# Second to sixth weight unit one place later in the output parts of a fused attention and expert kernel

## The chip, the cores and the metric

The kernel runs on one core of one Trainium2 chip. The metric is the device time of one execution in microseconds (us), the median over the runs. TensorE (PE) multiplies, VectorE (DVE), ScalarE (ACT) and GpSimd (POOL) work elementwise, SyncE (SP) issues DMAs; ACT and POOL issue DMAs too. Sixteen DMA engines move the data of all queues.

## The reference

```python
x = x + attn(cond(x, itok_B_0_7, cond_w), Wq, bq, Wk, bk, Wv, bv, Wo)
x = x + ffn(cond2(x, itok_B_1_198, cond2_w), Wr, br, W1, W2)

cond:  einsum('bct,bcd->bdt', x, weights[subject])      # x is (32, 64, 512)
attn:  q = h @ Wq.T + bq; k, v the same; 16 heads of 128, 4 key/value heads
       sq, sk = elu(q) + 1, elu(k) + 1
       kv = einsum('bhsd,bhse->bhde', sk, v)
       out = einsum('bhsd,bhde->bhse', sq, kv) / (sq . sum_s sk + 1e-6) @ Wo.T
ffn:   16 blocks of 128, the 4 with the highest router value of each token
       y = sum over those blocks of gelu(x @ W1_block.T) @ W2_block.T
```

## The kernel before

The 32 batch rows are worked in NG = 4 groups g of 8 (512 tokens), each in NP = 4 pairs p of 128 tokens. All products are in fp16, each operand split in a high and a low half: ACT writes the high half (an `ACTIVATE` copy), DVE or POOL the low half (value minus high half), and PE takes three matmuls for a product (`product`, line 1426 is where each is recorded). Each engine has a program of its own, in the order written out by hand, and semaphores tie them together.

Of each group the kernel does a wide part and then a second one. The wide part (`wide_part`) makes the 16 query heads (`wide`), and behind them `heads(g, n)` for 16 rows of attention output. ACT reads a query head from PSUM into e and u (`q_read`), DVE and ACT make sq of it. Each attention row n is normalised by DVE (`normalise`), copied by ACT (`att_high(g, n)`, line 756), its low half made by DVE (`att_low`, line 1099), and turned by SP with a DMA transpose into mids (`turn`, line 380). Three row buffers are used in turn: two in att and one in xres, so `att_high(g, n)` waits for the transpose of row n - 3.

The second part, here the output part, is the rest of `body(g)` for g = 0, 1, 2. It holds the last rows of attention (11 to 15), the output projection of group g (`output(g, p, c)`, PE into Q, reading mids), and the keys and values of group g + 1: `project(g + 1, p, 0)` makes K in PSUM bank F[0], `project(g + 1, p, 1)` V in F[1]; DVE adds the bias (`k_bias` line 1042, `v_bias` line 1051), ACT exponentiates (`k_expo`, line 709), DVE takes the maximum (`k_max`, line 1057), ACT and POOL split (`k_high` line 719, `v_high` line 724, POOL lines 575 and 577). Then `kv_product(g + 1, p, n)` for n = 0 to 3 makes sk times v, again in F[0] for even n and F[1] for odd, and ACT and DVE read it out (`kvprod_high` line 732, `kvprod_low` line 1064). On PE an output product of twelve matmuls stands between most kv products. A bank is written again only when DVE has counted its last reading in `f_read`.

Into this part the preparation of the expert weights W1 and W2 is laid, in 16 units of 128 x 1024 numbers: units 0 to 5 in body(0), 6 to 11 in body(1), 12 to 15 in body(2). `v = units(g)` lists them, v[0] to v[5]. All use one pair of buffers, stage (which is e) and split (which is u), free in this part:

- `fetch(v)` (ACT queue, line 765) loads 512 KB into e; it waits until the low half of the unit before is made (`st_lo`).
- `split_high(v)` (ACT, line 772) writes the high half to u; it waits for the fetch (`st_in`) and for the store of the unit before (`st_out`).
- `split_low(v)` (DVE, line 1216) writes the low half.
- `keep(v)` (ACT queue, line 777) stores 512 KB to ws_dram and then issues the next fetch:

```python
def keep(v):
    act.wait_ge(st_lo, v + 1)
    act.dma_start(ws_d[v, :, :, :], split.rearrange("p a k n -> p a (k n)")).then_inc(st_out, 16)
    if v + 1 in units(v // 6):
        fetch(v + 1)
```

`wide_part(g + 1)` on ACT begins with `act.wait_ge(st_out, 16 * units(g)[-1] + 16)`: e and u are taken back for the query heads once the last unit is stored. Meanwhile SP loads and stores residual rows, and in body(0) it fills xg_dram with zeros (`fill`). POOL scatters rows with indirect DMAs in body(1) and body(2) (line 587).

In body(2), which has four units, the steps of v[4] and v[5] are left out (`if len(v) > 4`).

Of the kernel before, what the change touches and what calls it, by code (L numbers as in the profile page):

```python
# [66 lines left out]
def adaln_attn_ffn(nc, x_d, i1_d, i2_d, cw_d, cw2_d, wq_d, wk_d, wv_d, wo_d, bq_d, bk_d, bv_d,  # L67
                   wr_d, br_d, w1_d, w2_d, x1_d, mask_d, out_d):
    ctx = ExitStack()
    with ctx:  # L70
# [577 lines left out]
        def _(act):  # L648
# [54 lines left out]
            def k_expo(g, p, f, order=STEADY):  # L703
                act.wait_ge(f_read, f + read(order, "k", p))
                if g or p:
                    act.wait_ge(sk_lo, g * NP + p)
                if g >= 2 and p == 0:
                    act.wait_ge(scat[0], 64 * (g - 1))
                nc.scalar.activation(kf, ku[:], ACT.Exp, bias=negone[:]).then_inc(k_exp, 1)
# [64 lines left out]
# [6 lines that stand above are left out]
# [54 lines left out]
            def body(g, f):  # L834
                wide_part(g)
                v = units(g)
                cond_high(g + 1, 0)
                cond_high(g + 1, 1)
                fetch(v[0])
                att_high(g, 10)  # L840
                att_high(g, 11)
                cond_high(g + 1, 2)
                att_high(g, 12)
                cond_high(g + 1, 3)
                split_high(v[0])
                att_high(g, 13)
                k_expo(g + 1, 0, f)
                keep(v[0])
                att_high(g, 14)
                k_high(g + 1, 0)  # L850
                v_high(g + 1, 0, f)
                att_high(g, 15)
                k_expo(g + 1, 1, f)
                k_high(g + 1, 1)
                split_high(v[1])
                v_high(g + 1, 1, f)
                keep(v[1])
                kvprod_high(g + 1, 0, n1=3)
                split_high(v[2])
                kvprod_high(g + 1, 0, n0=3)  # L860
                keep(v[2])
                k_expo(g + 1, 2, f)
                k_high(g + 1, 2)
                v_high(g + 1, 2, f)
                kvprod_high(g + 1, 1, n1=1)
                split_high(v[3])
                kvprod_high(g + 1, 1, n0=1, n1=2)
                keep(v[3])
                kvprod_high(g + 1, 1, n0=2)
                if len(v) > 4:  # L870
                    split_high(v[4])
                k_expo(g + 1, 3, f)
                k_high(g + 1, 3)
                if len(v) > 4:
                    keep(v[4])
                v_high(g + 1, 3, f)
                kvprod_high(g + 1, 2, n1=2)
                if len(v) > 4:
                    split_high(v[5])
                kvprod_high(g + 1, 2, n0=2)  # L880
                if len(v) > 4:
                    keep(v[5])
                kvprod_high(g + 1, 3)

            def last_body(g):
                load_w2(0)
# [106 lines left out]
        def _(dve):  # L993
# [253 lines left out]
            def body(g):  # L1247
                wide_part(g)
                v = units(g)
                cond_low(g + 1, 0)  # L1250
                cond_low(g + 1, 1)
                att_low(g, 10)
                normalise(g, 11)
                att_low(g, 11)
                normalise(g, 12)
                cond_low(g + 1, 2)
                att_low(g, 12)
                normalise(g, 13)
                cond_low(g + 1, 3)
                split_low(v[0])  # L1260
                k_bias(g + 1, 0)
                att_low(g, 13)
                normalise(g, 14)
                k_max(g + 1, 0)
                v_bias(g + 1, 0)
                att_low(g, 14)
                normalise(g, 15)
                k_bias(g + 1, 1)
                att_low(g, 15)
                k_max(g + 1, 1)  # L1270
                add_res(g, 0)
                split_low(v[1])
                v_bias(g + 1, 1)
                kvprod_low(g + 1, 0, n1=3)
                split_low(v[2])
                kvprod_low(g + 1, 0, n0=3)
                add_res(g, 1)
                k_bias(g + 1, 2)
                k_max(g + 1, 2)
                v_bias(g + 1, 2)  # L1280
                kvprod_low(g + 1, 1, n1=1)
                split_low(v[3])
                kvprod_low(g + 1, 1, n0=1)
                add_res(g, 2)
                if len(v) > 4:
                    split_low(v[4])
                k_bias(g + 1, 3)
                k_max(g + 1, 3)
                v_bias(g + 1, 3)
                kvprod_low(g + 1, 2, n1=2)  # L1290
                if len(v) > 4:
                    split_low(v[5])
                kvprod_low(g + 1, 2, n0=2)
                kvprod_low(g + 1, 3)
                add_res(g, 3)

# [515 lines left out]
```

## Time and profile before

| | us |
|---|---|
| median of 3 runs | 807.68 |
| lowest, highest | 802.81, 816.16 |
| the profiled execution | 805.84 |
| its span | 804.1 |
| PE busy in it | 725.0 (90%) |
| DVE busy | 438.5 (55%) |
| ACT busy | 345.1 (43%) |
| POOL busy | 211.0 (26%) |

The span is the time from the first to the last instruction of the profiled execution. A busy share of PE is no bound by itself; what counts is which wait ends last in a stage. The three output parts lie at about 113 to 180, 252 to 320 and 392 to 461 us.

### The profile page before, as it was taken

What the parts mean: (1) busy time and instruction counts of PE and PEld (TensorE: products, weight loads), DVE (VectorE), ACT (ScalarE), POOL (GpSimd) and SP (SyncE); (2) the same over time, 40 slices, a digit from 0 to 9 for tenths busy, and PEclk for the clock granted to TensorE, in tenths of its full rate; (3) what the DMA queues carried; (4) which work ended last, traced back from release to release, by engine and by line L of the source; (5) the groups of instructions that cost most, each with busy time, mean ns of one, the idle gap of its engine ahead of it and who ended that gap; (6) DMA issues with size and microseconds to landing.
All of it is one profiled execution on the core that took longest, in us unless ns stands there. A gap on an engine that the chain in (4) does not pass through costs nothing.

```text
span 804.1 us, 14130 instructions
## 1 busy us (share of the span) xinstructions
PE 725.0 (90%) x5105; PEld 385.3 (48%) x5105; DVE 438.5 (55%) x903; ACT 345.1 (43%) x602; POOL 211.0 (26%) x228
## 2 busy tenths in 40 slices
PE   7999999999889999988999998879977997889990
PEld 3445554445455444545544444435654453445540
DVE  3689966335877534587753248952132333454632
ACT  4579753237545323755532275522223343342100
POOL 3330222113146211214621130441000004326272
PEclk9999999999999999999999999999999998999996
DMA  6657999944369743536993086998899979988774
GB/s 203 251 171 288 241 232 285 317 167 107 71 136 242 203 146 107 116 62 169 180 232 121 28 227 119 165 285 210 136 219 262 229 184 251 225 253 275 263 213 153
DMA packets 209208, 155.67 MB, mean 194 GB/s; under 512 B 159732, under 2 KB 163828, under 8 KB 209140
## 3 DMA queue, kind: packets, MB, share of 16 engines
q1 hardware_dynamic: 185732, 97.04, 51.7%
q0 software_dynamic: 9600, 31.46, 12.4%
q10 hardware_dynamic: 13808, 26.25, 10.6%
q8 instruction: 43, 0.70, 0.4%
q14 instruction: 25, 0.20, 0.1%
HBM read 56.15 MB, written 61.87 MB: 147 GB/s over the span
## 4 chain that ended last, share of the span: by engine, by line
PE 61%; DVE 13%; DMA 8%; issue 6%; ACT 4%; SPq 4%; POOL 2%; another core or an unknown queue 1%; ACTq 0%; POOLq 0%
PE Q L1426 35%; PE F L1426 14%; PE M L1426 11%; DMA mids<-xres 3%; DVE sq L1076 2%; DVE e L1071 2%; ACT u L740 1%; DMA kvf<-sk 1%; POOL mids L631 1%; SPq L513 1%; DVE att L1099 1%; DMA x_dram<-xres 1%; PE Q L1649 1%; DVE att L1090 1%
## 5 line engine op out<-in xcount | busy, mean ns | idle before, releaser
L1426 PE MATMUL Q<-hT,wa 128*128 128x512 f16 x960 | 228.3, 389 | 0.0
L1426 PE MATMUL Q<-wb,mids 128*128 128x512 f16 x768 | 177.8, 381 | 6.0 <-issue 3.9
L1426 PEld LDWEIGHTS Q<-hT,wa 128*128 128x128 f16 x960 | 91.2, 100 | 104.0 <-issue 13.2
L1426 PEld LDWEIGHTS Q<-wb,mids 128*128 128x128 f16 x768 | 71.6, 98 | 88.6 <-issue 6.8
L1426 PE MATMUL F<-wkv,hT 128*128 128x512 f16 x384 | 86.5, 379 | 0.4 <-issue 0.4
L569 POOL TENSOR_TENSOR xs<-xin,xs 128x512 f16<-128x512 f32 x28 | 33.1, 1181 | 175.2 <-ACT cws L676 175.2
L739 ACT ACTIVATE e<-Q,bq 128x512 f32<-128x512 f32 x64 | 43.9, 687 | 74.5 <-PE Q L1426 44.8
L1426 PE MATMUL M<-kv,sq 128*128 128x129 f16 x768 | 55.8, 223 | 21.6 <-DVE sq L1076 18.2
L1071 DVE SCALAR_TENSOR_TENSOR e<-e,u 128x512 f32<-128x512 f32 x64 | 45.6, 712 | 51.0 <-ACT u L740 47.0
L1426 PEld LDWEIGHTS M<-kv,sq 128*128 128x128 f16 x768 | 49.1, 99 | 40.3 <-DVE sq L1076 21.6
L631 POOL DMA_INDIRECT mids<-y_dram,slot x40 | 39.6, 990 | 109.2 <-DMA y_dram<-vs 97.9
L1426 PEld LDWEIGHTS F<-wkv,hT 128*128 128x128 f16 x384 | 36.9, 98 | 43.9 <-issue 0.9
L575 POOL TENSOR_TENSOR sk<-kvf,sk 128x512 f16<-128x512 f32 x16 | 20.1, 1258 | 141.8 <-ACT sk L719 141.8
L1064 DVE TENSOR_TENSOR kv<-F,kv 128x258 f16<-128x258 f32 x48 | 19.6, 425 | 65.4 <-ACT kv L732 65.4
L746 ACT ACTIVATE sq<-e 128x512 f16<-128x512 f32 x64 | 49.7, 776 | 1.1 <-issue 1.1
L1076 DVE TENSOR_TENSOR sq<-e,sq 128x512 f16<-128x512 f32 x64 | 47.8, 747 | 0.0
L1090 DVE TENSOR_TENSOR att<-M,rden 128x512 f32<-128x512 f32 x64 | 44.2, 691 | 2.2
L732 ACT ACTIVATE kv<-F 128x258 f16<-128x258 f32 x48 | 17.4, 382 | 64.3 <-PE F L1426 63.3
L740 ACT ACTIVATE u<-Q,bq 128x512 f32<-128x512 f32 x64 | 43.6, 681 | 0.0
L587 POOL DMA_INDIRECT xg_dram<-kvf,slot x24 | 26.7, 1113 | 57.8 <-DVE slot L1203 41.7
L756 ACT ACTIVATE att<-att 128x512 f16<-128x512 f32 x43 | 26.7, 621 | 34.2 <-DVE att L1090 13.2
L1426 PE MATMUL Q<-wkv,wb 128*128 128x512 f16 x128 | 39.4, 379 | 0.0
(173 smaller groups left out, 987.2 us busy)
## 6 DMA issues: line engine op xcount, KB each, us to landing
xg_dram<-rows SPq DMA_DIRECT2D x64, 256.0 KB, 3.4
e<-in_w_dram ACTq DMA_DIRECT2D x16, 512.0 KB
ws_dram<-u ACTq DMA_DIRECT2D x16, 512.0 KB, 3.0
y_dram<-sk SPq DMA_DIRECT2D x32, 256.0 KB
y_dram<-vs SPq DMA_DIRECT2D x32, 256.0 KB, 3.2
xin<-in_x_dram SPq DMA_DIRECT2D x16, 256.0 KB, 3.0
mids<-in_wq_dram SPq DMA_DIRECT2D x4, 1024.0 KB, 9.2
mids<-in_wo_dram SPq DMA_DIRECT2D x4, 1024.0 KB, 5.3
```

What stands on the lines that cost most here:

```text
L569: pool.tensor_tensor(xs[:, s, 1, :], x1k[p] if (layer, g) == (1, GS) else xin[:, s, :], xs[:, s, 0, :], ALU.subtract)
L575: pool.tensor_tensor(sk[:, s, 1, :], kf, sk[:, s, 0, :], ALU.subtract).then_inc(sk_lo, 1)
L587: pool.indirect_dma_start(xg_d, bass.IndirectOffsetOnAxis(ap=slot[:, m, k:k + 1], axis=0), turned_rows[p], None).then_inc(scat[p], 16)
L631: pool.indirect_dma_start(cb[c][k], None, y_d[0:2048 * (m // NP + 2), :], bass.IndirectOffsetOnAxis(ap=slot[:, m, k:k + 1], axis=0)).then_ ...
L739: nc.scalar.activation(e[:, s, :], Q[s][:], ACT.Exp, bias=bq[:, h:h + 1], scale=1.0 / WS)
L740: nc.scalar.activation(u[:, s, :], Q[s][:], ACT.Identity, bias=bq1[:, h:h + 1], scale=1.0 / WS).then_inc(q_free[s], 1)
L746: nc.scalar.activation(sq[:, (h // GQ) % 2, 0, :, h % GQ // 2, :, h % 2], e[:, h % 2, :].rearrange("p (b s) -> p b s", b=GB), ACT.Copy).th ...
L756: nc.scalar.activation(att16s[m % 3][:, 0, :, :], att[:, s, :, :], ACT.Copy).then_inc(att_hi, 1)
L1071: nc.vector.scalar_tensor_tensor(out=e[:, s, :], in0=e[:, s, :], scalar=1.0, in1=u[:, s, :], op0=ALU.min, op1=ALU.max).then_inc(e_ready, 1)
L1076: nc.vector.tensor_tensor(sq[:, (h // GQ) % 2, 1, :, h % GQ // 2, :, h % 2], e[:, h % 2, :].rearrange("p (b s) -> p b s", b=GB), sq[:, (h ...
L1090: nc.vector.tensor_tensor(att[:, n % 2, :, :].rearrange("p (b a) d -> p a b d", a=2), Mq[:, :, 0:2 * DV].rearrange("p a (b d) -> p a b d", ...
L1426: last = nc.tensor.matmul(out, lhs(a), rhs(b), start=(k == 0 and q == 0), stop=(k == n - 1 and q == len(PASSES) - 1))
```

## The change

Only the order of steps on ACT and DVE within the output part changes; PE, POOL and SP have the same programs, and the same instructions run. The first unit is still fetched and split where it was, but its `keep`, and with it the fetch of the second unit, moves from behind `k_expo(g + 1, 0)` to behind `att_high(g, 15)`. The second unit is split behind the first kv copy of p = 0 (before: ahead of `v_high` of p = 1), the third behind `k_expo` of p = 2 (before: behind the third kv copy of p = 0), the fourth behind the third kv copy of p = 1 (before: the first), the fifth behind `k_high` of p = 3 and ahead of its `v_high` (before: ahead of its `k_expo`), the sixth behind the third kv copy of p = 2 (before: the second). Each `keep` moves accordingly. On DVE the `split_low` steps stand at the matching places; those of the third and fifth unit now stand ahead of `v_bias` of p = 2 and p = 3.

```diff
@@ -845,42 +845,43 @@ (ACT, body)
                 split_high(v[0])
                 att_high(g, 13)
                 k_expo(g + 1, 0, f)
-                keep(v[0])
                 att_high(g, 14)
                 k_high(g + 1, 0)
                 v_high(g + 1, 0, f)
                 att_high(g, 15)
+                keep(v[0])
                 k_expo(g + 1, 1, f)
                 k_high(g + 1, 1)
+                v_high(g + 1, 1, f)
+                kvprod_high(g + 1, 0, n1=1)
                 split_high(v[1])
-                v_high(g + 1, 1, f)
+                kvprod_high(g + 1, 0, n0=1, n1=2)
                 keep(v[1])
-                kvprod_high(g + 1, 0, n1=3)
+                kvprod_high(g + 1, 0, n0=2)
+                k_expo(g + 1, 2, f)
                 split_high(v[2])
-                kvprod_high(g + 1, 0, n0=3)
+                k_high(g + 1, 2)
                 keep(v[2])
-                k_expo(g + 1, 2, f)
-                k_high(g + 1, 2)
                 v_high(g + 1, 2, f)
-                kvprod_high(g + 1, 1, n1=1)
+                kvprod_high(g + 1, 1, n1=3)
                 split_high(v[3])
-                kvprod_high(g + 1, 1, n0=1, n1=2)
+                kvprod_high(g + 1, 1, n0=3)
                 keep(v[3])
-                kvprod_high(g + 1, 1, n0=2)
-                if len(v) > 4:
-                    split_high(v[4])
                 k_expo(g + 1, 3, f)
                 k_high(g + 1, 3)
                 if len(v) > 4:
+                    split_high(v[4])
+                v_high(g + 1, 3, f)
+                if len(v) > 4:
                     keep(v[4])
-                v_high(g + 1, 3, f)
-                kvprod_high(g + 1, 2, n1=2)
+                kvprod_high(g + 1, 2, n1=3)
                 if len(v) > 4:
                     split_high(v[5])
-                kvprod_high(g + 1, 2, n0=2)
+                kvprod_high(g + 1, 2, n0=3)
+                kvprod_high(g + 1, 3, n1=1)
                 if len(v) > 4:
                     keep(v[5])
-                kvprod_high(g + 1, 3)
+                kvprod_high(g + 1, 3, n0=1)
@@ -1269,28 +1270,28 @@ (DVE, body)
                 att_low(g, 15)
                 k_max(g + 1, 1)
                 add_res(g, 0)
+                v_bias(g + 1, 1)
+                kvprod_low(g + 1, 0, n1=1)
                 split_low(v[1])
-                v_bias(g + 1, 1)
-                kvprod_low(g + 1, 0, n1=3)
-                split_low(v[2])
-                kvprod_low(g + 1, 0, n0=3)
+                kvprod_low(g + 1, 0, n0=1)
                 add_res(g, 1)
                 k_bias(g + 1, 2)
                 k_max(g + 1, 2)
+                split_low(v[2])
                 v_bias(g + 1, 2)
-                kvprod_low(g + 1, 1, n1=1)
+                kvprod_low(g + 1, 1, n1=3)
                 split_low(v[3])
-                kvprod_low(g + 1, 1, n0=1)
+                kvprod_low(g + 1, 1, n0=3)
                 add_res(g, 2)
+                k_bias(g + 1, 3)
+                k_max(g + 1, 3)
                 if len(v) > 4:
                     split_low(v[4])
-                k_bias(g + 1, 3)
-                k_max(g + 1, 3)
                 v_bias(g + 1, 3)
-                kvprod_low(g + 1, 2, n1=2)
+                kvprod_low(g + 1, 2, n1=3)
                 if len(v) > 4:
                     split_low(v[5])
-                kvprod_low(g + 1, 2, n0=2)
+                kvprod_low(g + 1, 2, n0=3)
                 kvprod_low(g + 1, 3)
                 add_res(g, 3)
```

## Rows read from the trace of the kernel before

**Rows 1.** The page: its head, and the chain's shares by engine

```profile
span 804.1 us, 14130 instructions
...
PE 61%; DVE 13%; DMA 8%; issue 6%; ACT 4%; SPq 4%; POOL 2%; another core or an unknown queue 1%; ACTq 0%; POOLq 0%
```

**Rows 2.** Windows, the three output parts: busy us (instructions), clock, DMA share, GB/s

```profile
112.80:180.10 67.30, 67.26 (x408) 32.36 (x408) 32.29 (x58) 22.89 (x39) 9.53 (x8) 1.00 0.88 255
252.50:319.70 67.20, 67.20 (x411) 32.31 (x408) 31.42 (x55) 22.69 (x39) 14.51 (x14) 1.00 0.60 173
392.20:461.50 69.30, 67.42 (x411) 32.22 (x408) 29.25 (x53) 20.39 (x38) 14.06 (x14) 1.00 0.58 139
```

**Rows 3.** Timelines of PE, SP and ACT's queue, third part: start, us, engine, what

```profile
405.26 2.75 PE L1426 MATMUL F<-wkv,hT 128*128 128x512 f16 x12
409.89 2.77 PE L1426 MATMUL Q<-wb,mids 128*128 128x512 f16 x12 [1.89 <-DMA mids<-xres]
...
399.75 3.40 SPq L380 DMA_TRANSPOSE mids<-xres  x1
...
403.67 0.34 ACTq L777 DMA_DIRECT2D ws_dram<-u  x1
```

**Rows 4.** DMA queues in 407 to 410 (two rows) and 411 to 414 us

```profile
q10 hardware_dynamic: 286, 0.82, 89.5%
q1 hardware_dynamic: 493, 0.12, 17.9%
...
q1 hardware_dynamic: 2716, 0.68, 120.5%
```

**Rows 5.** Timeline of ACT and its queue, second part

```profile
298.59 0.39 ACT L732 ACTIVATE kv<-F 128x258 f16<-128x258 f32 x1 [2.76 <-PE F L1426]
...
306.09 0.63 ACT L719 ACTIVATE sk<-kvf 128x512 f16<-128x512 f32 x1 [0.76 <-DVE kvf L1057]
...
306.48 0.45 ACTq L765 DMA_DIRECT2D e<-in_w_dram  x1
307.19 0.63 ACT L724 ACTIVATE vs<-kvf 128x512 f16<-128x512 f32 x1 [0.48 <-DVE kvf L1051]
...
310.61 1.06 ACT L772 ACTIVATE u<-e 128x1024 f16<-128x1024 f32 x1 [0.17 <-DMA e<-in_w_dram]
313.20 0.39 ACT L732 ACTIVATE kv<-F 128x258 f16<-128x258 f32 x1 [1.54 <-PE F L1426]
```

**Rows 6.** Timeline of ACT, first part: two fetches and the splits that waited

```profile
123.56 0.84 ACTq L765 DMA_DIRECT2D e<-in_w_dram  x1
...
131.84 1.06 ACT L772 ACTIVATE u<-e 128x1024 f16<-128x1024 f32 x1 [0.28 <-DMA e<-in_w_dram]
...
166.83 0.47 ACTq L765 DMA_DIRECT2D e<-in_w_dram  x1
...
172.82 1.06 ACT L772 ACTIVATE u<-e 128x1024 f16<-128x1024 f32 x1 [2.02 <-DMA e<-in_w_dram]
```

**Rows 7.** Timeline of DVE, second part

```profile
305.36 0.69 DVE L1057 SCALAR_TENSOR_TENSOR kvf<-kvf,ku 128x512 f32<-128x512 f32 x1 [0.79 <-ACT kvf L709]
306.47 0.69 DVE L1051 SCALAR_TENSOR_TENSOR kvf<-F,bv 128x512 f32<-128x512 f32 x1 [0.42 <-PE F L1426]
...
311.70 1.23 DVE L1216 SCALAR_TENSOR_TENSOR u<-e,u 128x1024 f16<-128x1024 f32 x1 [0.80 <-ACT u L772]
```

**Rows 8.** Timeline of PE, second part: kv products of p = 2 and 3

```profile
309.51 0.51 PE L1426 MATMUL F<-vs,sk 64*128 64x129 f16 x6
...
315.93 0.65 PE L1426 MATMUL F<-vs,sk 64*128 64x129 f16 x12
```

**Rows 9.** Line 777, the 16 stores of units

```profile
DMA to landing us min/median/max: 2.6/3.0/6.2
```

**Rows 10.** Windows around two gaps of PE, columns as in rows 2

```profile
372.00:384.00 12.00, 9.29 (x71) 5.99 (x72) 9.01 (x20) 7.85 (x14) 7.60 (x9) 0.86 0.91 226
404.00:410.00 6.00, 4.12 (x29) 2.09 (x28) 4.63 (x11) 2.52 (x6) 1.29 (x2) 1.00 1.13 237
```

## The prediction

> **What bounds the kernel now.** I read the page first. The reader is to see there that the span is 804.1 us and that the chain that ended last runs for 61% on TensorE (PE) [rows 1]; DVE has 13%, DMA waits 8%, each of the others less. So only an idle stretch of PE is worth time. The change touches three stretches, the output parts of `body(0)`, `body(1)` and `body(2)`. The stages by windows, cut from the products behind the twelfth row of `heads` to the first matmul of the next wide part, show how PE stands in each: 67.26 of 67.30 us busy in the first, 67.20 of 67.20 in the second, 67.42 of 69.30 in the third, all at a granted clock of 1.00 [rows 2]. Two of the three have nothing to give, and the third has 1.88 us. Then the timelines of PE, ACT, DVE and SP in these stretches, for the slack of each hand-over, and last the DMA queues around PE's one gap.
>
> **The order of the moved steps.** Behind one another stand: fetch of a unit (512 KB, e), `split_high` (ACT, reads e, writes u), `split_low` (DVE), `keep` (store of 512 KB, and the next fetch is issued in it, 0.4 us later). The cycle is not shortened by the change, no instruction is added or removed; every step from the first `keep` on is issued later, and its neighbours on ACT and DVE swap sides with it. ACT's and DVE's queues are passed; SP's and POOL's programs are unchanged, but SP's transposes share the DMA engines with the moved transfers.
>
> **First step: the first `keep` behind row 15.** In the third part PE has its gap at 409.89, for the transpose of row 12 (xres), issued at 399.75 [rows 3]. The old `keep(v[0])` issued its store at 403.67, inside that wait, and the next fetch right behind. The queue view says what ran at the end of it: in 407 to 410 ACT's queue (q10) moved 0.82 MB at 89.5% of the engines, SP's (q1), the transposes, only 0.12 MB at 17.9%. In 411 to 414, with q10 quiet, q1 alone moved 0.68 MB in 3 us, 0.23 MB per us [rows 4]. Those 0.12 MB would take 0.5 us at that pace, so the transpose could land near 408 and not at 409.85. PE is ready at about 408.0 (405.26 plus the 2.75 of its twelve matmuls). `att_high(15)` waits for the same transpose, because row 15 uses row 12's buffer; so a `keep` behind it can never again lie before this landing. The gain is bounded by the gap, 1.89 us, and by 0 if the transposes are late for themselves (they started long before ACT's store). I take 1.4: most of it, since the share of q10 is so large, less half a microsecond for a tail. In the first two parts PE doesn't wait for a transpose, so the same step gains 0 there.
>
> The Trainium skill, "DMA: Bandwidth & Descriptors", section "Queues, rings and completion order", says that each engine takes the rows of queues in turn, packet by packet; by that the transposes would have kept a fair share of packets and the gain would be near 0. The rows show 89.5% against 17.9% of the time; I go by them.
>
> **Second step: units 2 to 4, one place later.** The second part serves for the times; the first is the same 139.65 us earlier. The fourth `keep` follows `kvprod_high(.., 1)`, whose last copy stands at 298.59, so the fifth unit is fetched at about 299.0 [rows 5]. It is wanted when `k_high(.., 3)` is through, 306.6. That leaves 7.6 us. What a fetch takes: 4.13 us in the second part (306.48 to 310.61, where its reader waited for it), 5.99 and 8.28 in the first, beside fills and transposes [rows 5, 6]. So it has landed, or at the long end is 0.7 us late. The second to fourth fetches, placed the same way between their new neighbours, have 5.5 us or more. What waits behind their splits on ACT and DVE are single kv copies, and `k_high` and `v_bias` of p = 2; between two kv products PE has an output product of twelve matmuls, about 2.7 us (as the one at 409.89 [rows 3]), which covers a split on ACT (1.06) and on DVE (1.23) after one another with 0.4 left, and a bank is wanted only two kv products later, so 3 us are left. `v_bias` of p = 2 loses about 1.1 us (on ACT the split already runs under `k_max`), less than the 2.4 that I work out next for p = 3 with the same slack. I put these at 0; without the cover, a split in the way costs 2.3.
>
> **Third step: the fifth unit's split now stands before `v_high(.., 3)` and `v_bias(.., 3)`.** That is the first place where cover runs out. `k_max` starts at 305.36, `k_high` at 306.09, `split_high(v[4])` then takes 306.63 to 307.7 (1.06), `split_low` 307.7 to 308.9 (1.23, less the overlap), and only then `v_bias` runs, 308.9 to 309.6. It stood at 306.47 before [rows 7]. PE's second kv product of p = 2 writes the bank F[1] that `v_bias` empties, and is due at 309.51 [rows 8]. So 2.4 us of slack are used up, and a stall of 0.1 us is left; I put 0.1 for each of the first two parts. If the fetch is 0.7 late it is 0.8.
>
> **Fourth step: the sixth unit.** `keep(v[4])` now follows `v_high(.., 3)`, which moves from 307.19 to 309.6; the fetch goes out at 310.0 in place of 306.48. With 4.13 us it lands at 314.1. `split_high(v[5])` stands on ACT behind the third copy of `kvprod_high(.., 2)`, issued about 313.2, so ACT waits 0.6 us and is through at 315.2; behind it is queued the fourth copy. On DVE the fourth `kvprod_low(.., 2)` stands behind `split_low(v[5])`, 315.2 to 316.4, and runs to 316.8. PE wants that bank for the second product of the pair that starts at 315.93, that is at about 316.3: 0.5 us of stall. The second part thus costs 0.1 + 0.5 = 0.6. In the first part the same fetch goes out at 170.4 and meets the end of SP's last four fills; the old one, at 166.83, ran with the whole of them and took 5.99 [rows 6]. With 5.99 the stall is 2.4, with 4.13 it is 0.5; I take 0.9, nearer the quiet one, because 3.5 us of the fills' time is over. First part: 0.1 + 0.9 = 1.0. The third part has four units and neither of these steps.
>
> By the Trainium skill, "DMA: Bandwidth & Descriptors", section "Anatomy of one DMA — SWDGE (gpsimd) path", a transfer is about 2.0 us plus its bytes at 436 GB/s; that would be an estimate of 3.2 us for a fetch, and both 0.5 stalls would go, since the data would be there before ACT asks. The trace's 4.13 is longer, and it carries the store before it.
>
> **The end of the part.** The sixth store is issued at about 316.9, and ACT's next wide part waits for it before its first line. It lands in a median of 3.0 us (2.6 to 6.2) [rows 9], so at 319.9; ACT gets there behind the last kv copies, half a us after the window's end at 319.7 plus the stall [rows 2], 320.8. Cost 0. With 6.2 us it is 323.1, about 2.3 us late; the first two query heads take PE 5.4 us before it wants a bank back, which covers most of it. So 0 to 0.5, and I take 0.
>
> **The sum.** +1.0 (first part) + 0.6 (second) - 1.4 (third) = +0.2 us on a span of 804.1. The profiled execution took 805.84, 1.74 outside its span. The executions before are 802.81, 805.84, 807.68 and 816.16; their middle is 806.8, 0.9 under the median shown, which has one high run among three. I forecast 807.0.
>
> **The rivals.**
> A, slower: the last fetches are as slow as the slowest rows. Place: ACT's wait at `split_high(v[5])`. With 5.99 us in both parts the stalls are 0.8 + 2.4 and 0.1 + 2.4, 5.7 together, and with no gain in the third +5.7: 812.5. It becomes slower by 2% (16 us) only if the fetch takes some 7 us more than 4.13 in both parts; the longest shown is 8.28. One thing adds to it: where PE idled 2.71 of 12 us the granted clock fell to a mean of 0.86, some of it at 1.2 GHz, while 1.88 idle of 6 us left it at 1.00 [rows 10]. A stall near 2.7 us would cost another 0.14 x 12 = 1.7 us. [...] For: both fetches shown of the first part are this slow or slower [rows 6]. Against: they ran beside fills or transposes that the new times mostly miss. Chance 0.17, and 0.03 for the case beyond 2%.
> B, a clear gain: the third part gives its whole 1.89 and the others cost nothing, the fetch being quicker than 4.13. -1.9: 805. For: the stalls of 0.1 and 0.5 are of the size of my rounding. Against: all of the 2.4 us of slack before `v_bias` is used. Chance 0.2.
> C, nothing anywhere: the gap at 409.89 stays, moved to the next transposes, and the others cost their 1.6: 808.4. For: the transpose is slow by itself, it took 10.1 us from issue to PE's start, 4 of them before ACT's store was issued. It is also what the fair turns cited above would give. Against: the shares of rows 4. Chance 0.15.
> The forecast, a small gain and small losses that nearly cancel: 0.44. For a large gain I see no room: 0.01.
>
> **How the numbers follow.** The mechanisms span -1.9 to +5.7 around 806.8, so 805 to 812.5; the executions scatter from 802.8 to 816.2, more than any mechanism. The range 801 to 814.5 leaves out about 2 in 10: the high runs as a median, and A beyond its price. 2% is about what a measurement of this kernel can tell from no change. Same: 0.44 + 0.2 + 0.15 + 0.17 = 0.96; slower 0.03; faster 0.01.
>
> **What would show it.** In the changed profile: PE's gap before the output product of row 12 in the third part shrinks from 1.89 to under 0.7, and the store of `keep(v[0])` lies behind `att_high(15)` (right), or the gap stays (C). In the first two parts, PE shows a gap of 0 to 0.3 us at the second kv product of p = 2, and one of 0.3 to 2.4 at the second product of p = 3, put down to DVE's kv copy; ACT waits at its last split for the DMA of e. `v_bias` of p = 3 starts about 2.4 us later against PE than before. PE busy against the windows should read about 67.2 of 68.3, 67.2 of 67.8 and 67.4 of 67.9. The prediction is wrong if a gap over 3 us shows in any of the parts, if the wide part starts late on the store, or if time moves outside these three stretches.

## The result

| | median us | lowest to highest | runs |
|---|---|---|---|
| before | 808.66 | 801.46 to 824.04 | 26 |
| changed | 811.91 | 804.68 to 818.75 | 26 |

The ratio of changed to before is 1.0059, 95% interval 1.0031 to 1.0087. On 808.66 us that is 4.8 us more (2.5 to 7.0). The ratio compares fast executions alone, so these 4.8 us are not the difference of the two medians. The 812 us that were measured lie inside the range, but the forecast was no change and the kernel became measurably slower, though by much less than 2%. It went the way of rival A.

The profiled execution of the changed kernel took 810.52 us, span 808.8 (before: 805.84 and 804.1). The first view compares the three output parts by windows, with the columns of [rows 2]. Here they are cut a little finer, from the first matmul of the third output product to the first matmul of the next wide part. First fence before, second changed.

```profile
112.84:180.14 67.30, 67.30 (x408) 32.33 (x409) 32.25 (x58) 22.93 (x40) 9.53 (x8) 1.00 0.88 255
252.49:319.79 67.30, 67.30 (x412) 32.33 (x409) 31.43 (x55) 22.72 (x40) 14.52 (x14) 1.00 0.60 173
392.16:461.52 69.36, 67.47 (x411) 32.26 (x408) 29.29 (x53) 20.41 (x38) 14.10 (x14) 1.00 0.58 139
```

```profile
115.84:186.82 70.98, 69.11 (x408) 32.87 (x409) 32.95 (x58) 22.77 (x40) 10.06 (x8) 0.98 0.81 241
258.80:327.85 69.05, 67.75 (x412) 32.57 (x409) 32.76 (x58) 22.69 (x40) 14.54 (x13) 1.00 0.59 169
398.24:465.54 67.30, 67.30 (x412) 32.34 (x409) 29.44 (x53) 20.28 (x38) 15.05 (x14) 1.00 0.60 143
```

The reader is to see that the same work, about 410 matmuls, takes 67.30 us when nothing stops PE. The first part lost 3.68 us, the second 1.75, the third gained 2.06: +3.37 of the 4.7 us between the two spans. The rest is outside: the changed execution was already 3.0 us late where its first part begins, which the change can't have done, and won some of that back in the wide parts. Most of what it won is in the wide part behind the second output part (first line before, second changed):

```profile
319.79:392.16 72.37, 65.60 (x520) 37.46 (x519) 53.77 (x137) 45.23 (x83) 25.46 (x27) 0.95 0.56 119
327.85:398.24 70.39, 63.60 (x521) 36.76 (x520) 52.95 (x137) 45.24 (x83) 24.81 (x27) 0.98 0.56 122
```

PE has the same two waits there, of 3.8 and 2.8 us, in both executions. In the kernel before the granted clock fell after both of them, in the changed one only after the first.

Where PE stood still in the first part, by its timeline (the wait in brackets is what ended last):

```profile
169.72 0.51 PE L1427 MATMUL F<-vs,sk 64*128 64x129 f16 x6
170.16 2.77 PE L1427 MATMUL Q<-wb,mids 128*128 128x512 f16 x12
174.79 0.51 PE L1427 MATMUL F<-vs,sk 64*128 64x129 f16 x6 [1.87 <-DVE kvf L1052]
175.24 4.26 PE L1427 MATMUL Q<-wb,mids 128*128 128x512 f16 x12
179.43 0.75 PE L1427 MATMUL F<-vs,sk 64*128 64x129 f16 x12
```

PE waits 1.87 us for `v_bias` of p = 3 (now line 1052), at the place of [rows 8]. Twelve matmuls behind the gap then take 4.26 us and not 2.77: another 1.49 us, gone to the clock. What stood ahead of `v_bias` is in ACT's timeline of the same part:

```profile
153.55 0.68 ACTq L765 DMA_DIRECT2D e<-in_w_dram  x1
...
163.43 1.06 ACT L772 ACTIVATE u<-e 128x1024 f16<-128x1024 f32 x1 [4.24 <-DMA e<-in_w_dram]
164.39 0.37 ACT L732 ACTIVATE kv<-F 128x258 f16<-128x258 f32 x1
165.77 0.34 ACTq L777 DMA_DIRECT2D ws_dram<-u  x1
166.16 0.45 ACTq L765 DMA_DIRECT2D e<-in_w_dram  x1
...
171.82 1.06 ACT L772 ACTIVATE u<-e 128x1024 f16<-128x1024 f32 x1 [1.75 <-DMA e<-in_w_dram]
174.77 0.63 ACT L724 ACTIVATE vs<-kvf 128x512 f16<-128x512 f32 x1 [1.89 <-DVE kvf L1052]
```

The fourth unit's fetch took 9.88 us (153.55 to 163.43). That made the fifth fetch go out only at 166.16; its split ended near 172.9, `split_low` followed, and `v_bias` after that. The kernel before had a fetch at almost the same time, its fifth, beside SP's four fills of 153.79; it took 7.97 us:

```profile
153.32 0.45 ACTq L765 DMA_DIRECT2D e<-in_w_dram  x1
...
161.29 1.06 ACT L772 ACTIVATE u<-e 128x1024 f16<-128x1024 f32 x1 [1.96 <-DMA e<-in_w_dram]
```

In the second part PE's gap is at the second kv product of p = 3, with the sixth fetch behind it (first fence PE, second ACT, to be held against [rows 8] and [rows 5]):

```profile
322.43 0.51 PE L1427 MATMUL F<-vs,sk 64*128 64x129 f16 x6
324.12 0.51 PE L1427 MATMUL F<-vs,sk 64*128 64x129 f16 x6 [1.19 <-DVE kv L1065]
```

```profile
316.37 0.45 ACTq L765 DMA_DIRECT2D e<-in_w_dram  x1
...
321.42 1.06 ACT L772 ACTIVATE u<-e 128x1024 f16<-128x1024 f32 x1 [1.33 <-DMA e<-in_w_dram]
```

In the third part the 1.89 us of [rows 3] are gone. The store of the first keep now follows row 15's copy on ACT, at 415.21, and the product of row 12 starts without a wait:

```profile
413.92 2.75 PE L1427 MATMUL Q<-wb,mids 128*128 128x512 f16 x12
...
415.21 0.34 ACTq L777 DMA_DIRECT2D ws_dram<-u  x1
```

### The profile page after: what moved, and what is told of

It is laid out like the page before. It is cut to its first block, busy times and chain, and to the rows that moved or that the text cites. A ratio compares the mean times of both kernels' runs of the same rounds, so it can differ in the third digit from the quotient of the medians.

```text
span 808.8 us, 14130 instructions
## 1 busy us (share of the span) xinstructions
PE 728.8 (90%) x5105; PEld 387.8 (48%) x5105; DVE 439.1 (54%) x903; ACT 345.2 (43%) x602; POOL 212.5 (26%) x228
## 4 chain that ended last, share of the span: by engine, by line
PE 60%; DVE 12%; DMA 9%; SPq 7%; issue 6%; ACT 3%; POOL 2%; another core or an unknown queue 1%; ACTq 0%; POOLq 0%; DVEq 0%
PE Q L1427 33%; PE F L1427 14%; PE M L1427 11%; DMA e<-in_w_dram 3%; SPq L373 2%; DVE sq L1077 1%; DVE e L1072 1%; DMA y_dram<-vs 1%; POOL mids L631 1%; DMA x_dram<-xres 1%; SPq L513 1%; SPq L380 1%; DMA kvf<-sk 1%; DVE wa L1314 1%; PE Q L1650 1%
## 5 line engine op out<-in xcount | busy, mean ns | idle before, releaser
L1427 PE MATMUL M<-kv,sq 128*128 128x129 f16 x768 | 57.5, 226 | 22.3 <-DVE sq L1077 17.4
```

The costliest lines, as they stand in the source:

```text
L1427: last = nc.tensor.matmul(out, lhs(a), rhs(b), start=(k == 0 and q == 0), stop=(k == n - 1 and q == len(PASSES) - 1))
```

## The experiments

The kernels were timed beside the kernel before, and ratios are to it; the one with light scatters has a single execution. "New" and "old" order mean the changed kernel's and the kernel before's. Two sorts of gaps are told apart. Late gaps stand at or behind the second kv product of p = 2; they are the price of the change. The other sort is PE's wait for row 12's transpose; to shorten it is the change's gain. Both are read off PE's timeline of each kernel and stand together in a table at the end of this section. There is one trace of each kernel.

**The new order in the third part only.**

```diff
+ def body(g, f): (body_new if g == 2 else body_old)(g, f)     # ACT; the same on DVE
```

> The new order only in the third output part (g = 2, four units); the first two keep the old one. Theory: the traces show 203.96 us of output parts before and 207.33 after, +3.68 in the first, +1.75 in the second, -2.06 in the third; so this kernel has the gain alone: third part 67.3 us with no gap of PE, the others 67.3, 2 us (0.25%) faster than before. Rival (the loss lies outside the parts, where the changed execution was already 3.0 us late at its first output product): no difference to before beyond the scatter, or slower, and the parts say nothing. Rival 2 (the gap before row 12's product comes and goes between executions): third part has a gap here too.

Measured: ratio 1.0005 (0.9973 to 1.0037), so the 2 us are not seen in the time; its median is 810.43. The third part had no wait for row 12 and no late gap, as the theory says (68.03 us long, with 0.39 us of another wait, for hT). But in the second part, with the old order, this execution waited far longer for a transpose than the kernel before had:

```profile
277.20 4.61 PE L1534 MATMUL Q<-wb,mids 128*128 128x512 f16 x12 [7.36 <-DMA mids<-att]
...
253.99:330.67 76.68, 69.32 (x412) 32.67 (x409) 31.15 (x55) 22.50 (x40) 14.11 (x14) 0.96 0.66 152
```

So the wait for row 12 comes and goes between executions, from none to 7 us, at one and the same order. A trace of one execution gives only a sample of what the first keep's place is worth. The second rival is thus right in part: the wait varies by itself.

**The new order in the first two parts only.**

```diff
+ def body(g, f): (body_new if g < 2 else body_old)(g, f)
```

> The new order in the first and second part, the old one in the third. Theory: the losses alone: first part about 70 to 71 us, second about 69, the third back at 69.4; 5.4 us (0.7%) slower than before and 2 us slower than the changed kernel. Rival (loss outside the parts): same as the changed kernel, parts near 67.3.

Measured: 1.0047 (1.0012 to 1.0082), 3.8 us slower, as slow as the changed kernel within its interval. The rival (parts near 67.3) falls: late losses of 1.31 us in the first part and 4.02 in the second. The theory's other half, 2 us slower than the changed kernel, isn't seen in the time. The loss of the second part is a gap of 1.77 us and a slow group behind it:

```profile
324.92 0.51 PE L1534 MATMUL F<-vs,sk 64*128 64x129 f16 x6 [1.77 <-DVE kv L1119]
325.37 4.45 PE L1534 MATMUL Q<-wb,mids 128*128 128x512 f16 x12
```

The 1.87 us gap of p = 2 was not there in the first part; it was 0.19 us. The fourth fetch took 7.72 us this time and not 9.88. The third part, in the old order, had no wait at all. The second lost 2.68 us in its first half to a wait for hT, and this is a transpose's lateness too: ACT waited for one before `att_high`, DVE behind ACT, and the making of hT stands behind that in DVE's program.

```profile
264.11 0.63 ACT L756 ACTIVATE att<-att 128x512 f16<-128x512 f32 x1 [7.34 <-DMA mids<-att]
...
267.13 4.45 PE L1534 MATMUL F<-wkv,hT 128*128 128x512 f16 x12 [2.68 <-DVE hT L1079]
...
274.49 0.34 ACTq L777 DMA_DIRECT2D ws_dram<-u  x1
```

The last line is the first keep's store. It went out 7 us behind this wait, so it can't have caused it: the transposes are sometimes late without it.

**The third part new, its first keep at the old place.**

```diff
 # the new order of the third part
                 k_expo(g + 1, 0, f)
+                keep(v[0])
                 att_high(g, 14)
...
                 att_high(g, 15)
-                keep(v[0])
```

> As the one with the new order in the third part only, but there the first keep (and the second fetch) stands at its old place, ahead of row 14. Theory (the first keep's store is what delays row 12's transpose): PE's gap of 1.9 us is back, third part 69.3, time as before. Rival (another of the moved steps made the gap go, or it comes and goes by itself): no gap, third part 67.3.

Measured: 1.0014 (0.9974 to 1.0053). The wait is back where the theory puts it, third part 69.36 us, and the second part (old order) had one of 2.47 us too. Alone it is weak evidence, since the wait also comes and goes at the old place; the table at the end has all of them.

```profile
251.29:321.24 69.95, 67.48 (x411) 32.26 (x409) 33.05 (x58) 22.51 (x40) 13.92 (x14) 1.00 0.68 167
394.38:463.74 69.36, 67.48 (x412) 32.28 (x409) 29.14 (x53) 20.24 (x38) 14.67 (x14) 1.00 0.57 139
...
412.11 2.12 PE L1534 MATMUL Q<-wb,mids 128*128 128x512 f16 x9 [1.88 <-DMA mids<-xres]
```

**Only the fifth and sixth unit at their new places, in the first two parts.**

```diff
 # ACT, from k_expo(g + 1, 3) on as in the changed kernel, all ahead of it as before; DVE the same from add_res(g, 2) on
```

> First and second part: the first four units as before the change, only the fifth and sixth at their new places; third part old. Theory A, as forecast (the loss is in the places of the fifth and sixth unit themselves): PE waits 0.1 to 0.3 us for v_bias at the second kv product of p = 2 in both parts and 0.5 to 1.2 at the second product of p = 3; 1 to 1.5 us in each part, 2 to 3 in all. The 1.87 us gap of the first part goes, since the fifth fetch goes out 6 us earlier. Theory B (the loss is in the places alone and the fetch's time doesn't matter): the first part keeps its 1.87 and 3.7 us.

Measured: 1.0023 (0.9977 to 1.0068), too wide to judge the time. The gaps are plain: 0.19 us at p = 2 in both parts, then 0.69 and 1.97 at p = 3; late losses 1.26 and 4.23 us. The places of the fifth and sixth unit alone are enough for the loss. The 1.87 us gap stayed away as theory A says, but it had stayed away in the kernel before this one as well, so this doesn't decide against theory B. The sum is above the 2 to 3 us of theory A, because the 1.97 us gap was once more followed by twelve matmuls in 4.45 us. The third part, in the old order, was 71.11 us long: besides 1.62 us for row 12 it waited 1.50 us for hT.

**The changed kernel with the last twelve fills issued at once, behind row 15.**

```diff
                 load_res(0, 1)
-                fill(47, 52)
+                fill(47, 64)
...
-                fill(52, 56)
-                fill(56, 60)
-                fill(60, 64)
```

> The changed kernel, with SyncE's last twelve fills of xg_dram issued together with the five ahead of them, behind row 15's transpose, and not between the residual loads. Theory (in the changed kernel's first part the fourth fetch took 9.9 us beside four fills, issued 153.55, read 163.43; this made the fifth late, and PE waited 1.87 us for v_bias): no fills beside the fourth to sixth fetches, which take 4 to 5.5 us; the first part has no more than 0.3 us before the second kv product of p = 2, and 0.5 to 1.8 at the second product of p = 3, length about 68 to 69 us in place of 70.98; 2 us faster than the changed kernel. Rival (the places alone make the gap): 1.87 us and 70.98 us stay.

Measured: 0.9986 (0.9941 to 1.0030) to before, so 0.7% below the changed kernel's ratio, with intervals that all but touch. The first part lost 1.13 us and not 3.68. The fourth fetch, with the last fill issued about 4 us before it, took 5.80 us and its split waited 0.16:

```profile
152.36 0.45 ACTq L762 DMA_DIRECT2D e<-in_w_dram  x1
...
158.16 1.06 ACT L769 ACTIVATE u<-e 128x1024 f16<-128x1024 f32 x1 [0.16 <-DMA e<-in_w_dram]
...
179.35 0.51 PE L1424 MATMUL F<-vs,sk 64*128 64x129 f16 x6 [0.56 <-DVE kv L1062]
```

That the fills slow the fetch is well supported: seven fetches issued between 151.0 and 154.2 us beside fills, whose readers waited for them, took 6.93 to 9.88 us, one of them issued at 152.37 and this one at 152.36. That they made the 1.87 us gap is not shown by this trace. The kernel with the first two parts new has the same places and the fills between the loads, and it too had only 0.19 us there and a late loss of 1.31. The rival (the places alone give 1.87 and 3.7 us) falls by both. The second part, which has no fills either way, lost 2.12 us late.

**The changed kernel with the fifth unit's split behind `v_bias`** and behind the first kv copy of p = 2; DVE's `split_low` likewise.

```diff
                 k_high(g + 1, 3)
-                split_high(v[4])
                 v_high(g + 1, 3, f)
+                kvprod_high(g + 1, 2, n1=1)
+                split_high(v[4])
+                kvprod_high(g + 1, 2, n0=1, n1=2)
                 keep(v[4])
-                kvprod_high(g + 1, 2, n1=3)
+                kvprod_high(g + 1, 2, n0=2, n1=3)
```

> The changed kernel, but the fifth unit's split stands behind v_high and v_bias of p = 3 and the first kv copy of p = 2. Theory: v_bias then runs when V is there, so no gap at the second kv product of p = 2 in any part (0.19 and 1.87 us in the changed kernel); the fifth keep and the sixth fetch go out 1 us later, so the gap at the second kv product of p = 3 grows, to 1 to 2.5 us in both parts. In all about as slow as the changed kernel or 1 us faster. Rival (the loss is v_bias's place and no more): both gaps gone, parts 67.3.

Measured: 1.0054 (1.0015 to 1.0093). No gap at p = 2, and 1.50 and 1.25 us at p = 3; late losses 1.87 and 1.63. So PE still waits at the next product, as the theory said, though not longer than in the other kernels with late places (0.56 to 1.97 us there). The rival (the loss is v_bias's place and no more) falls.

**The kernel before with light scatters.** It leaves out the scatter of the tokens' rows into the experts' pages.

```diff
-                    pool.indirect_dma_start(xg_d, ..., turned_rows[p], None)
+                    pool.dma_start(xg_d[..., 0:16], turned_rows[p][:, 0:16])      # 4 KB for 256 KB
```

> The kernel before, with POOL's 48 scatters of rows (256 KB each) made into plain stores of 4 KB at the same places in its program: the rows never get to the experts' pages. It asks what makes PE wait for a transpose (1.89 us in the third part before; 7.36 and 2.47 us in the second part of other executions of the old order). Theory A (the transposes queue up behind the scatters' traffic, the first keep's store only adds to it): with the scatters gone there is no wait for a transpose in the second and third part though the first keep is at its old place, parts 67.3. Theory B (it is the store and fetch of the first keep): the third part still has 1 to 2 us of wait.

Measured, in one execution: 802.19 us, and the three parts, old order and all, are free of gaps:

```profile
112.64:179.94 67.30, 67.30 (x408) 32.34 (x409) 33.16 (x58) 22.90 (x40) 9.47 (x8) 1.00 0.88 254
252.31:319.61 67.30, 67.30 (x411) 32.31 (x409) 33.41 (x58) 22.79 (x40) 9.47 (x8) 1.00 0.54 151
392.61:459.91 67.30, 67.30 (x412) 32.36 (x409) 31.02 (x56) 20.91 (x38) 9.46 (x8) 1.00 0.46 120
```

This fits theory A: the first keep's store at its old place makes PE wait only where the transposes are already late behind the scatters' traffic. Since four of the ten old-place parts in the table below had no wait with the full scatters either, one trace with two such parts supports this and doesn't prove it. The first part supports it too: POOL's scatters begin at 231.9 us in the kernel before, and no first part of any trace has a wait for row 12, five full kernels with the old place included.

**The catch-up order.** The first keep stands behind row 15 and the second unit as in the changed kernel, the third and fourth as soon as their fetches can have landed, the fifth and sixth as before the change. On ACT (DVE's `split_low` steps move likewise):

```diff
 # to the changed kernel
                 kvprod_high(g + 1, 0, n0=2)
+                split_high(v[2])
+                keep(v[2])
                 k_expo(g + 1, 2, f)
-                split_high(v[2])
                 k_high(g + 1, 2)
-                keep(v[2])
                 v_high(g + 1, 2, f)
-                kvprod_high(g + 1, 1, n1=3)
+                kvprod_high(g + 1, 1, n1=2)
                 split_high(v[3])
-                kvprod_high(g + 1, 1, n0=3)
                 keep(v[3])
+                kvprod_high(g + 1, 1, n0=2)
 # from here, and on DVE from add_res(g, 2), as in the kernel before
```

> All three parts: the first keep behind row 15 and the second unit's split behind the first kv copy of p = 0, as in the changed kernel, but the third and fourth unit are split as soon as their fetches can have landed (third behind the last kv copy of p = 0, fourth behind the second of p = 1), so that the fifth and sixth are at the places of the kernel before. Theory (the loss is the lateness carried to the fifth and sixth unit, the gain is the first keep's place): no gap at the second kv products of p = 2 and 3; parts 67.3, except waits for transposes, which are no longer than in the changed kernel; 4 to 5 us faster than the changed kernel and up to 2 us faster than before, where the transposes wait as in its trace. Rival (any unit moved later costs PE): gaps at other kv products, slower than before.

Measured: 0.9966 (0.9933 to 0.9999). The interval ends just under 1, so a gain over the kernel before is barely shown. The ratio is 0.9% below the changed kernel's (1.0059 / 0.9966), and the two intervals are apart: with the fifth and sixth unit back at their old places the order is faster than the changed one. No late gap in any part; the third still waited 0.84 us for row 12:

```profile
113.94:181.23 67.29, 67.29 (x408) 32.34 (x409) 33.04 (x58) 22.89 (x40) 9.46 (x8) 1.00 0.84 255
253.61:320.91 67.30, 67.30 (x411) 32.36 (x409) 31.34 (x55) 22.84 (x40) 14.43 (x14) 1.00 0.62 172
393.88:462.20 68.32, 67.48 (x412) 32.26 (x409) 28.97 (x53) 20.46 (x38) 14.13 (x14) 1.00 0.60 141
```

ACT waited for fetches more here than before, 7.8 us in 7 splits against 4.4 in 4, and PE for none of them: lateness costs only where it stands ahead of a bank that PE is due to write.

**The catch-up order with the first keep at the old place.**

```diff
+                keep(v[0])        # ahead of att_high(g, 14)
-                keep(v[0])        # behind att_high(g, 15)
```

> As the catch-up order, but the first keep (store and second fetch) is back at its old place, ahead of row 14, in all three parts. Theory (the first keep behind row 15 is worth what PE waits for row 12's transpose, on average 1.9 us in a second or third part with the old place against 0.2 with the new one in the traces so far): PE waits for row 12's transpose in the second or third part, 1 to 3 us in one of them; no gap at the later kv products; about as the kernel before, 2 to 3 us slower than the catch-up order. Rival (the catch-up order is faster by something else in the later places): as fast as the catch-up order.

Measured: 1.0000 (0.9965 to 1.0035), as before and 0.3% above the catch-up order, as the theory says; but the two intervals overlap, so the times don't exclude the rival. Again no late gap; PE waited 2.20 us for row 12 in the third part.

**The catch-up order with the fills at once.**

```diff
+                fill(47, 64)      # as above
```

> The catch-up order together with the last twelve fills issued at once behind row 15. In the catch-up order the fetches of the first part were already early enough for PE (no gap there), so theory: same as the catch-up order, first part 67.3, 2 to 3 us faster than before; rival: the seventeen fills in a row hold up the second fetch and make a gap at the first kv products, 1 us or more.

Measured: 0.9988 (0.9954 to 1.0022). Parts of 67.44, 67.30 and 67.30 us, the shortest of any kernel that does all the work, and the rival's early gap isn't there (the first part lost 0.14 us). Its time can't be told from the catch-up order's, nor from before.

**The table.** Late loss: time from the first kv product of p = 0 to the wide part, less the 46.34 us it takes without a wait. Wait for row 12: PE's idle time before that output product. Waits for hT are in neither column.

| kernel | late loss, parts 1, 2 | first keep in parts 2, 3 | wait for row 12, parts 2, 3 |
|---|---|---|---|
| before | 0, 0 | old, old | 0, 1.89 |
| changed | 3.68, 1.75 | new, new | 0, 0 |
| third part new | 0, 0 | old, new | 7.36, 0 |
| first two new | 1.31, 4.02 | new, old | 0, 0 |
| third new, its keep old | 0, 0 | old, old | 2.47, 1.88 |
| last two units new | 1.26, 4.23 | old, old | 0, 1.62 |
| changed, fills at once | 1.13, 2.12 | new, new | 1.46, 0 |
| changed, fifth split behind v_bias | 1.87, 1.63 | new, new | 0, 0 |
| catch-up | 0, 0 | new, new | 0, 0.84 |
| catch-up, keep old | 0, 0 | old, old | 0, 2.20 |
| catch-up, fills at once | 0.14, 0 | new, new | 0, 0 |

Every part with the fifth and sixth unit a place late lost 1.1 to 4.2 us, ten of ten; no other first or second part lost more than 0.14. With the first keep at the old place the wait for row 12 was 1.7 us on average over ten parts, with the new one 0.2 over twelve. One part with 7.36 us makes much of the 1.7; without it the average is 1.1.

## Why the prediction was wrong, step by step

What failed are three terms of the sum. The fourth unit of the first part stood at 0 in the second step. The sixth unit's fetch stood at 4.13 us in the fourth step, and the clock behind a gap under 2.7 us at 0. Together the two parts were forecast to lose 1.6 us; they lost 5.43 us in the changed execution.

**The first step**, the keep behind row 15, was right in kind. It forecast 1.4 us for the third part; the gap of 1.89 us was gone and the part 2.06 shorter. That the size came out so near is in part luck, since the wait is anything from 0 to 7.36 us in one execution at the old place; the averages say 1.5 us. "In the first two parts PE doesn't wait for a transpose, so the same step gains 0 there" was read off one execution and was wrong for the second part, where PE waited 7.36 and 2.47 us at the old place in two others. That error was to the kernel's favour. The fair turns between queues, quoted from the Trainium skill, "DMA: Bandwidth & Descriptors", section "Queues, rings and completion order", were read as leaving the gap as it was. The averages of 1.7 and 0.2 us speak against that reading, though no timed difference settles it.

**The second step** failed for the fourth unit. It gave the fourth fetch 5.5 us of room and said that all of these cost nothing. The fetch took 9.88 us in the changed execution. [rows 6] had an 8.28 us fetch, and I used it for the fifth unit's bound but not for the fourth. The row nearest in time, the 7.97 us fetch of 153.32 shown above, I left out altogether. And I never added up that a late unit makes each later one late, since each fetch is issued by the keep before it. The loss of 3.68 us in the first part comes out of this: 1.87 at p = 2, 1.49 of clock behind it, and the rest in small stretches of the later products. It is an occasional loss: with these places and the fills beside the fetch, the 1.87 us gap came in one of two traces (fourth fetch 9.88 and 7.72 us).

**The third step**, 0.1 us of stall before the second kv product of p = 2, was about right: 0.18 to 0.19 us in each part of these places where the fifth fetch was in time.

**The fourth step** had the right mechanism, place and queues; its fetch issued 36.61 us behind the first kv product, where the reckoning gave 36.55. The mis-sized term is the fetch: 4.13 us, from one row [rows 5]. At the old place it took 4.13 to 4.61 us in the second part of seven kernels, so that row was the fastest of its kind, but not by much; it is the new place that is slower. In the new place it took 5.05, 5.63, 5.83, 5.40 and 4.27 us in the second part of five kernels and 4.4 to 4.6 in the first part of four of them. The forecast gap of 0.5 became 1.19 to 1.97 in the second part, 0.56 to 1.50 in the first, where 0.9 was forecast. The mechanism can be read off exactly. In the seven parts that have these places and that no 1.87 us gap had delayed, the gap is the fetch's time less 3.86 us, to 0.01: 5.05 gives 1.19, 5.40 gives 1.54, 5.63 gives 1.77, 5.83 gives 1.97, and in the first parts 4.42 gives 0.56, 4.54 gives 0.69, 4.60 gives 0.74. So the reckoning of everything but the fetch was good to about 0.2 us. Why the fetch is slower there in the second part, with no fills, stays open. The estimate of 3.2 us by the Trainium skill, "DMA: Bandwidth & Descriptors", section "Anatomy of one DMA — SWDGE (gpsimd) path", was further off. That page gives its figure for DMAs that GpSimd issues, and these go out from ACT; no run shows a fetch that fast with the store ahead of it.

**The clock** stood in rival A with a condition that failed: I put its price, 1.7 us, at gaps near 2.7 us, because 1.88 us had left the clock alone [rows 10]. Gaps of 1.77, 1.87 and 1.97 us at the late kv products were each followed by a group at less than full clock, 1.5 to 1.7 us more. It nearly doubled each gap.

**The end of the part** cost nothing, as said: in the second part the sixth store went out at 323.76 and ACT went on at 328.37, straight behind its last kv copies.

**The sum.** Per execution the changed order loses on average 5.4 us in the first two parts (the four values of the changed kernel and of the one with two new parts) and gains about 1.5 us in each of the second and third (1.7 less 0.2): +2.3. The timed difference is 4.8, interval from 2.5, so by these averages more than half of it isn't accounted for. Outside the parts the traces make the gap wider. The wide part behind the second output part was 70.3 to 70.8 us long in the five kernels with a late loss before it, and 72.4 to 73.2 in the seven others. All twelve have the wait of 2.8 us in it; behind it the twelve matmuls took 0.85 us in the five and 1.04 to 1.48 in the seven. So the late loss moved time outside the three stretches, which the prediction had named as a sign of being wrong, and here it gave about 2 us back. What lies behind the third part took 341 to 350.5 us in the eleven kernels with full scatters, late or not, which hides a difference of a few microseconds. The traces thus show where PE stands still and the timed kernels show that the late places in the first two parts make the kernel slower: the one with the first two parts new is slower than before, and the changed one is slower than the catch-up order. How the 4.8 us add up stays open. Rival A's price of +5.7 is nearer than my forecast, but its mechanism was a fetch of 5.99 us in both parts, and the sixth unit's fetch at its late place took 4.27 to 5.83. Its chance of 0.17 was too small: both ends of a fetch's time were in the rows, and I took the fast one where nothing bounded it from above. The chance of 0.96 for less than 2% held.

## What to carry to other kernels

Where steps are chained (fetch, split, store, next fetch) and woven into another engine's fixed order, add the lateness up along the whole chain, with the slowest transfer that a trace shows, and see where the last links meet a buffer that the busy engine wants. Moving the first link for its own good is right; the later ones should be let run as soon as their data can be there, not all shifted by one place. And a wait on a congested DMA differs by microseconds from one execution to the next, so its worth is an average over traces, not the row of one.

## What the runs showed of the hardware

Waits of PE of about equal length had different outcomes for its clock. After 1.77 us idle, the granted clock of the next 5 us averaged 0.66 (the line below), so part of them ran at 1.2 GHz and part at 2.4. After 1.88, 2.20 and 2.47 us elsewhere, windows of 5 us that hold the wait's end read 1.00:

```profile
324.90:329.90 5.00, 4.98 (x22) 1.98 (x24) 0.72 (x2) 0.39 (x1) 0.00 (x0) 0.66 0.26 105
```

PE had worked for tens of microseconds without a marked wait ahead of each of these. The wait of 2.8 us in the wide part, at the same place of the program in all kernels, left the clock alone in some executions and not in others:

```profile
374.71 1.04 PE L1426 MATMUL M<-kv,sq 128*128 128x129 f16 x12 [2.82 <-DVE sq L1076]
...
382.29 0.85 PE L1427 MATMUL M<-kv,sq 128*128 128x129 f16 x12 [2.82 <-DVE sq L1077]
```

The first line is of the kernel before, the second of the changed one. The Trainium skill, "TensorE: Matmul & The Clock Gate", section "Part 1: The HAM clock gate (the "warmup" mystery)", says that the point at which the clock turns depends on a phase that runs freely and isn't reset when a kernel starts. The mixed outcomes agree with that; it wasn't tested by itself.

The same 512 KB fetch with a 512 KB store ahead of it took from 4.13 to 9.88 us, where its reader waited for it. In the first part, issued at 151 to 154 us beside four fills, it took 6.93 to 9.88 us in seven kernels, and 5.80 with the fills issued earlier. In the second part, where no fills run, the last fetch still varied from 4.13 to 5.83.
